# A two-stage product-key FFN kernel: scheduling tables, the owner of the row sums and of the diagonal term, and the opening matmuls

## The edit

It replaces most of the tables, gives all row sums to VectorE and the diagonal term to GpSimd, fetches rows by a table of its own, lets the product of a projection overwrite its row, and drops the ten opening products. The core of the diff:

```diff
-WARM = 10
-GATES_AT = [[2, 4, 6, 7, 9, 11, 12, 13], [0, 1, 3, 5, 7, 9, 10, 12]]
-DVE_GATES_FROM = 15
-SEARCH_AT = [{3: (1, 4, 5, 6), 1: (11, 11, 12, 13)}, {3: (0, 0, 3, 3), 0: (4, 5, 6, 6), 1: (13, 13, 14, 15)}]
-GROUPS = [[0, 0, 5, 1, 0, 1, 3, 3, 4, 3, 1, 2, 0, 1, 4, 1], [0, 0, 0, 0, 0, 0, 0, 6, 2, 4, 3, 4, 0, 4, 0, 5]]
-FETCH_AT = [1, 8]
-LAG = 2
-POOL_ADDS = [(1, 5), (22, 12)]
+GATES_AT = [[4, 5, 6, 7, 9, 11, 12, 13], [0, 2, 3, 4, 7, 8, 10, 12]]
+DVE_GATES_FROM = 16
+SEARCH_AT = [{3: (1, 2, 2, 6), 1: (8, 11, 12, 13)}, {3: (1, 1, 1, 2), 0: (3, 3, 3, 3), 1: (6, 10, 12, 15)}]
+GROUPS = [[0, 0, 0, 0, 2, 6, 4, 0, 4, 2, 2, 1, 2, 2, 3, 0], [0, 0, 0, 0, 1, 0, 5, 2, 4, 4, 0, 4, 0, 0, 4, 2]]
+FETCHES = [[1, 6, 2, 1, 1, 6, 3, 0, 2, 2, 1, 6, 1, 1, 7, 0], [0, 1, 0, 4, 0, 5, 3, 1, 0, 2, 3, 0, 9, 9, 15, 0]]
+LAG = 3
-LATE_AT = (6, 8, 11)
-EARLY_AT = [(7, 10, 10, 15, 16, 22), (25, 26, 26, 29, 31, 31)]
+LATE_AT = (4, 6, 8)
+EARLY_AT = [(8, 10, 13, 19, 22, 26), (26, 27, 27, 29, 30, 31)]
-NEXT_AT = [(1, 2, 2, 3, 4, 5), (2, 2, 4, 7, 9, 12)]
-NEXT_DVE = [(0, 2, 2), (2, 3, 6)]
+NEXT_AT = [(2, 2, 2, 3, 3, 3), (2, 2, 3, 4, 5, 6)]
+NEXT_DVE = [(1, 2, 2), (1, 3, 3)]
...
-            for h2 in range(2):
+            for h2, t in ((0, 2), (1, 3)):
                 sp.dma_start(wq[:, h2, :, :], wq_d[h2]).then_inc(wq_in[h2], 16)
-            for t in (2, 3):
                 sp.dma_start(xres[:, t, :], x_d[t]).then_inc(x_in[t], 16)
-            sp.wait_ge(const_c, 4)
+            sp.wait_ge(const_c, 1)
...
+            def pass_through(t):
+                pool.wait_ge(t1_done, branched(t))
+                pool.wait_ge(att_in, 16 * 6)
+                pool.tensor_tensor(xs[:, t, :], xs[:, t, :], dvec[:], ALU.mult).then_inc(through, 1)
+                pool.wait_ge(through, 2 * branched(t) - 1)
+                pool.tensor_tensor(xres[:, t, :], xres[:, t, :], xs[:, t, :], ALU.add).then_inc(through, 1)
...
+                    for k in fetched(s, i):
+                        gather(s, k)
...
-                if n >= 2:
-                    dve.wait_ge(projected, n - 1)
-                dve.scalar_tensor_tensor(out=products[:, n % 2, :], in0=rows[:, n % NROW, 0:D], scalar=1.0, in1=K[:, X_BANK[g], :],
+                row = rows[:, n % NROW, 0:D]
+                dve.scalar_tensor_tensor(out=row, in0=row, scalar=1.0, in1=K[:, X_BANK[g], :],
...
-            dve.memset(rows[:, 0:4, :], 0.0).then_inc(const_c, 1)
+            dve.memset(rows[:, 0:3, :], 0.0).then_inc(cleared, 1)
...
-                for c in range(KC):
-                    pe.matmul(K[:, TURN_BANK[1][t], c * P:c * P + P], uT[:, BRANCH.index(t) % 2, c * P:c * P + P], diag[:, c, :], start=c == 0, stop=False)
...
-            for _ in range(WARM):
-                pe.matmul(K[:, 7, 0:P], ident[:], ident[:], start=True, stop=True)
```

More of the change, by code:

```diff
@@ L209, in build_program @@
         y_done = sem("y_done")
-        diag_done = sem("diag_done")
+        through = sem("through")
         x2_done = sem("x2_done")
@@ L301, in build_program, with fetched @@
         DOWN_PICKS = [sum(g) for g in GROUPS]
+        def fetched(s, i):
+            return range(sum(FETCHES[s][:i]), sum(FETCHES[s][:i + 1]))
         def batch_at(s, i):
@@ L473, in _ @@
                     if s == 0 and k == TAKE_POOL[1]:
+                        pass_through(0)
+                    if s == 0 and k == TAKE_POOL[2]:
                         rstd(1, "ffn", 0)
-                for k in range(ALL_PICKS - NROW, ALL_PICKS):
-                    row_add(s, k)
                 if s == 0:
                     rstd(1, "pre", 1)
+                    pass_through(1)
                     rstd(1, "ffn", 1)
```

123 lines of the change are left out of this document (34 added, 89 removed).

## The program it belongs to

```python
x = x + 0.5 * ffn(layernorm(x))
x = x + attn(layernorm(x))
x = x + 0.5 * ffn(layernorm(x))

def attn(u):                       # a linear branch, no softmax
    state = butterfly(u @ W_b_rank @ W_b_state)      # rank 64, six levels of 2x2
    return state @ W_c_rank @ W_c_model + D_vec * u

def ffn(x):                        # 4 heads, top 8 of 128 keys on two sides, 4096 experts
    s1, i1 = top_k(q1 @ keys1, 8);  s2, i2 = top_k(q2 @ keys2, 8)
    scores, pk = top_k(s1[:, None] + s2[None, :], 8)
    idx = i1 * 128 + i2, picked by pk                # 32 experts a token
    hidden = silu(x . e_down[idx]) * relu(scores)
    return sum(hidden * e_up[idx])
```

## Where the time went without the edit

| what | value |
|---|---|
| median of 3 runs | 414.5 us (414.23 to 415.96) |
| the profiled execution, its own time | 411.42 us |
| its span (core 3, the slowest) | 409.9 us; the cores lie between 393.6 and 409.9 |
| busy on core 3: PE, DVE, POOL, ACT | 86%, 75%, 52%, 35% of the span |
| DMA | 52.35 MB, 128 GB/s mean |

### Its profile

How to read it: one execution, slowest core, us unless ns; L and a number is a source line. 1 busy time by engine, 2 the same in 40 slices (tenths; PEclk the granted TensorE clock), 3 DMA queues, 4 the chain that set the end, 5 groups by cost and what they waited for, 6 DMA issues and landing times.

```text
span 409.9 us, 6466 instructions; the slowest of 8 cores (393.6 to 409.9 us)
## 1 busy us (share of the span) xinstructions
PE 354.0 (86%) x1457; PEld 254.6 (62%) x1457; DVE 306.8 (75%) x869; ACT 142.0 (35%) x436; POOL 212.7 (52%) x240
## 2 busy tenths in 40 slices
PE   4699699899999899999997899998669989999700
PEld 4587588798888544465455778998558844444200
DVE  4387729697798999987567543884947989898397
ACT  1202244454441543443102424343516314344131
POOL 4550588476745687773003100257872875567720
PEclk9978678778888888899999999999897999999965
DMA  7960454513543666565331213145233467362112
GB/s 181 250 240 0 154 133 127 163 64 108 169 118 121 204 190 184 155 185 170 103 98 52 93 51 105 51 144 151 47 95 114 128 206 247 94 208 48 45 31 78
DMA packets 30854, 52.35 MB, mean 128 GB/s; under 512 B 17076, under 2 KB 17716, under 8 KB 30816
## 3 DMA queue, kind: packets, MB, share of 16 engines
q1 hardware_dynamic: 11808, 37.27, 29.6%
q0 software_dynamic: 19008, 14.66, 14.5%
HBM read 105.42 MB, written 1.05 MB: 260 GB/s over the span
## 4 chain that ended last, share of the span: by engine, by line
DVE 29%; PE 24%; issue 21%; POOL 8%; DMA 7%; ACT 4%; DVEq 3%; another core or an unknown queue 3%; SPq 0%; POOLq 0%; ACTq 0%
PE K L1004 9%; DVE K L790 7%; POOL rows L380 5%; DVE products L775 5%; DMA rows<-experts,idx 5%; PE K L989 4%; DVE i L671 3%; PE K L1012 3%; DMA xres<-x 2%; PE K L970 2%; PE K L952 2%; DVE v L666 2%; PE K L963 2%; POOL xres L366 2%
## 5 line engine op out<-in xcount | busy, mean ns | idle before, releaser
L380 POOL DMA_INDIRECT rows<-experts,idx x128 | 131.4, 1027 | 59.3 <-issue 31.3
L1004 PE MATMUL K<-xT,w 128*128 128x256 f32 x512 | 130.9, 417 | 4.4 <-issue 4.4
L1004 PEld LDWEIGHTS K<-xT,w 128*128 128x128 f32 x512 | 106.7, 212 | 22.6 <-issue 6.1
L1012 PE MATMUL K<-w,hid 128*128 128x512 f32 x256 | 117.8, 619 | 3.0 <-ACT tmp L550 1.8
L790 DVE SCALAR_TENSOR_TENSOR K<-rows,hval,K 128x512 f32<-128x512 f32 x118 | 88.9, 753 | 14.6 <-issue 6.2
L775 DVE SCALAR_TENSOR_TENSOR products<-rows,K 128x512 f32<-128x512 f32 x132 | 86.6, 682 | 13.5 <-DMA rows<-experts,idx 5.6
L1012 PEld LDWEIGHTS K<-w,hid 128*128 128x128 f32 x256 | 49.8, 197 | 65.6 <-issue 65.5
L529 ACT ACTIVATE hval<-hval 128x1 f32<-128x1 f32 x132 | 26.3, 200 | 95.3 <-DVE products L775 70.5
L989 PE MATMUL K<-hot 128*128 128x128 f32 x256 | 37.8, 311 | 8.7 <-ACT hot L521 5.6
L989 PEld LDWEIGHTS K<-hot 128*128 128x128 f32 x256 | 36.9, 225 | 12.0 <-issue 11.3
L408 POOL TENSOR_TENSOR gated<-eq,pick 128x256 f32<-128x256 f32 x16 | 13.8, 871 | 57.7 <-DVE eq L741 53.2
(11 more groups left out here) (85 smaller groups left out, 284.1 us busy)
## 6 DMA issues: line engine op xcount, KB each, us to landing
w<-weights SPq DMA_DIRECT2D x64, 512.0 KB
rows<-last_expert POOLq DMA_DIRECT2D x4, 512.0 KB
rows<-experts,idx POOLq DMA_INDIRECT x128
xres<-x SPq DMA_DIRECT2D x4, 256.0 KB, 9.7
wq<-query_weights SPq DMA_DIRECT2D x2, 512.0 KB, 8.3
y<-xres SPq DMA_DIRECT2D x4, 256.0 KB
keys<-keys_t SPq DMA_DIRECT2D x2, 128.0 KB, 7.3
M<-w_c_model SPq DMA_DIRECT2D x1, 128.0 KB, 7.6
```

The source lines that it names most:

```text
L380: pool.indirect_dma_start(slot, None, experts_d, bass.IndirectOffsetOnAxis(ap=idx[:, g, j - 1:j], axis=0), bounds_check=last_expert, oob_i ...
L1004: ins = pe.matmul(down_out(i)[:, b, :], duo_w[:, b, c * P:c * P + P], xT[:, c, DT:], start=c == 0, stop=c == KC - 1)
L1012: ins = pe.matmul(K[:, OUT_BANK[d], :], hid[:, u, d * P:d * P + P], duo_w[:, u % 2, :], start=u == 0, stop=u == STEPS - 1)
```

## Forecast, written ahead of the run

On core 3 TensorE was taken to bound both down phases and VectorE's picks the last 18 us. Terms 0 - 3.0 - 2.3 + 0 - 3 = -8.3 gave 403.1; the median, 3.1 higher, 406 us (400 to 411; 80% range 395 to 418).

## Measured

New time over old: 0.962, so faster.

The changed kernel took 406.6 us, the median of 10 runs (398.4 to 411.3), beside 415.0 for the kernel before in the same 10 rounds. The ratio is **0.962, 95% interval 0.957 to 0.968**: 3.8% faster. It is smaller than the ratio of the two medians because executions in which one die ran at a lower granted clock than the other are left out of it; the three in which no core's mean clock was under 0.914 took 398.4, 398.6 and 399.8 us.

The account below looks back on a forecast made before the run.

Parts of the forecast that it names:

- the opening's term: Opening: 0 us, between -3 and +2.4, an earlier start set against slower first work without the opening products.
- The clock: Down 0: granted clock 0.50 for 5 us behind the first gates' wait; half of 1.9 us won back, -0.9.
- a cold start: Opening: first transposition and queries, 0.60 + 3.81 us, all at half rate would cost +4.4, less 2 us: +2.4.
- Down 0: First down phase: -3.0 us, from shorter or removed waits at the gates, one new wait, and the clock.
- Up 0: First up phase: -2.3 us, as two tiles' diagonal matmuls leave TensorE and GpSimd takes the term, hidden.
- Down 1: Second down phase: 0 us, from -2.1 for diagonals, -1.3 for a wait and +3.3 for new waits.
- The wait at the sixth block: Down 1: some 3.5 us expected in place of core 6's 6.32 us wait for VectorE; counted as nothing.
- the slow rival: Stage 1: GpSimd's gates queue behind a fetch awaiting VectorE's sum, stopping ScalarE and TensorE; 421 us, chance 0.15.
- The end: Up 1 to the end: -3 us, from two more picks +2.5, earlier start -4.5 and gates on GpSimd -1.
- more is won: Down 0 and up 1: clock no longer falls and VectorE starts up 1 on time; 398 us, chance 0.12.
- The rival of ten extra sums: VectorE's ten extra sums at 0.64 us are not covered by what GpSimd loses; 411 to 414 us, chance 0.20.
- the rival of the cold opening: Opening: TensorE stays at 1.2 GHz until the down phase, about 11 us more; 417 us, chance 0.09.

Follow-up runs that it names:

- set 1: Runs on one chip of the kernel before (405.4 us) and four edited kernels, two edited from the kernel before or changed kernel by the opening products.
- diag_back: Changed kernel with the diagonal term back on TensorE, without GpSimd's two instructions a tile: 406.6 us, +0.3% against the kernel before.
- merge_early: Changed kernel with the second half of tile 1's merge at duo 12 of stage 0 instead of 13: 395.8 us, -2.4% against the kernel before.
- Set 3: Runs on another chip of the kernel before (412.1 us, 41 of 44 pairs low) and edited kernels with or without the ten opening products.
- before_gates: Kernel before with its first two gate blocks at duos 4 and 5 instead of 2 and 4: 419.4 us, +1.6% against the kernel before.
- before_noadds: Kernel before with all row sums on VectorE, GpSimd's ten left out: 423.4 us, +2.5% against the kernel before.

## Afterwards

### Why the prediction came out as it did

The forecast of 406 us and the range hold the median of 406.6. That is partly luck. The ten executions lie between 398.4 and 411.3 us, according to how many pairs of cores were low, and the sum had no term for that. By the ratio, 0.962 of 414.5 is 399 us, 7 us below the forecast. And on the same chip, at like clocks, the sum's terms came out with errors that cancel. This is set 1, the mean of the eight cores of one execution each, with mean clocks of 0.94 to 0.95:

| kernel | opening | down 0 | up 0 | down 1 | up 1 to the end | span |
|---|---|---|---|---|---|---|
| before_nowarm | 32.8 | 99.7 | 86.5 | 102.8 | 72.0 | 393.9 |
| diag_back | 31.1 | 99.8 | 85.1 | 106.4 | 68.4 | 390.8 |
| warm_back | 29.9 | 99.5 | 82.8 | 106.8 | 69.2 | 388.3 |
| merge_early | 31.3 | 96.6 | 82.7 | 106.3 | 69.0 | 385.9 |

Where a figure below is said to be from the table, it is the step from before_nowarm (the kernel before, no products) to warm_back (the changed kernel, with products). They differ in the products too, so the table says nothing on the opening's term.

- **The clock, the step that failed.** The rows showed 0.81 on core 3 from the opening on, and I took the opening products for warmth alone. I weighed a cold start, and gave half of 1.9 us for the clock behind the first gates. Set 3 shows for its chip that the products bring the early fall; on the chip of the result that is inferred, as no kernel with the one edit ran there. On core 3 the opening shrank by 6.3 us and not by 0, on core 6 by 3.6. Of these, 2.3 and 0.9 us lie ahead of the first key scores (19.33 to 17.01 and 18.34 to 17.41 us), and the rest behind, where the same instructions ran at a lower clock before.
- **The opening at equal clock: right in size.** Cost of the missing products 1.4 to 1.7 us, gain by the semaphore 2.0. First transposition 1.09 us, queries 5.3 to 6.7 instead of 3.81, forecast 1.2 and up to 7.6. It started at 7.0, not 8. Line 947 began at 30.2, not within 2 us of 36: a miss, mostly by the clock. Part 1 of "TensorE: Matmul & The Clock Gate" in the Trainium skill says that idle time puts the array at half rate; the slow first work agrees. By that rule alone the change should have lost 2.4 us here.
- **Down 0: the sum failed.** Two waits came as forecast: 2.47 us for ScalarE (2.2), 1.75 for VectorE (1.3). But the third block of gates waits 2.40 us where I had none, and line 971 5.29. TensorE's idle time in the phase grew from 6.8 to 16.6 us on core 3 and from 5.1 to 15.8 on core 6, where I had 2.1 less. The phase is still 3.9 and 0.3 us shorter, as the same matmuls kept TensorE busy for 13.7 and 11.0 us less at the higher clock. On cores 4 and 5, where the clock is alike, it is 0.7 and 1.8 us longer. The table has -0.2 with the long instruction, and -3.1 without it (merge_early). That GpSimd's and VectorE's instructions could meet was nowhere in my sum. And before_gates shows that the term rested on the picks' move, which I hadn't named.
- **Up 0: right in size, though not on core 3 and core 6.** -1.0 and -4.3 us there, against -2.3. Both hold the clock: on core 6 it was 0.81 up to 175 us before and 1.00 up to 170 after. And both hold a wait that I had not foreseen, before the first queries, with the queries slower behind it than their 3.73 us elsewhere:

```profile
176.93 5.44 PE L906 MATMUL K<-xT,wq 128*128 128x128 f32 x32 [3.98 <-issue]
```

```profile
174.57 5.34 PE L906 MATMUL K<-xT,wq 128*128 128x128 f32 x32 [2.83 <-ACT xT L453]
```

  On cores 4 and 5, with the clock at 0.81 to 0.83 in both, up 0 took 2.3 and 1.3 us less. The table has -3.7, of which the diagonal is 2.3 (diag_back).
- **Down 1: 0 forecast, a miss.** +1.9 and -0.4 measured, +1.6 and +2.5 on cores 4 and 5, and +4.0 in the table (+3.5 to merge_early). The wait at the sixth block was 4.10 us (3.5), 3.14 on core 6. The start of up 1 waited 3.99 us for ScalarE, the slow rival's chain in small. On core 3 8.9 us of idle time without a releaser on TensorE became 0.4, which is why only 1.9 shows. Which of the moved steps costs the rest was not tested.
- **The end.** -3 forecast, -6.9 on core 3 and nothing on core 6. Core 6 can't show it: TensorE at 0.81 is busy for 67.5 of its 71.6 us before and after. The table has -2.8 in the mean (-3.0 to merge_early), 1 us on die 0 and 5 on die 1, the die with idle time without a releaser.

The sum of core 6, -8.7 us, is close to the forecast's -8.3, but by other terms. The rival "more is won" (398) named the clock in down 0, with a chance of 0.12; it deserved more. The rival of ten extra sums (0.20) did not decide, but before_noadds shows that it was no small one: +10.5 us on the kernel before, all of it on one die. What they cost inside the changed kernel no run shows. In the rival of the cold opening, 8.83 us at 0.75 would be 4.4 us more at 0.50, not 5.3; it didn't come, the clock was 1.00 at 25 us.

### What to carry to other kernels

Before warming products are added or taken out, look at the granted clock of every pair of cores for the whole program and on more than one chip: their own 2 us are the small part. Then look at where it falls, early or late, since a low clock is hidden where another engine sets the pace and costs where TensorE does. A short VectorE instruction that lasts as long as a row of GpSimd work beside it is a lock; move it so that nothing is queued there, and follow who was waiting behind it before counting the gain, since a wait in a ring of four engines is mostly passed on. A number of a table that is tried alone (gates later, with the picks left) measures another kernel than the one in which all of it moved.
